# Windowed attention in a small language-model tower: the score product on 32x32 tiles, v placed by DMA, one gather per token row

### Which function is being tuned?

```python
base = emb_table[token_ids]
dom = domain_map[token_ids]
h = base
for d in range(8):
    mask = (dom == d)[..., None]
    h = h + 0.1 * mask * ((base @ W_exp[d].T) @ W_proj[d].T)
x = layernorm(h)
# 16 heads of 16 features; a query sees keys at distances
# that are multiples of 4, at or before it
q, k, v = (split_heads(x @ W.T + b) for W, b in ((Wq, bq), (Wk, bk), (Wv, bv)))
q = q / (4 * exp(beta))
ctx = softmax(q @ k.T + bias) @ v
h = h + ctx @ Wo.T + bo
x = layernorm(h)
logits = x @ Wg + bg
h = h + (x @ We + be) * max(softmax(logits))
```

### What does the change do?

The scores of a chunk are formed in one product instead of two, on 32x32 tiles: each quarter of the rows holds two heads, k is kept in two masked slots instead of four, and ScalarE writes those slots straight from PSUM, with the mask as the scale. v leaves PSUM in one activation into a plain tile, and SyncE issues 16 DMAs per chunk that spread it to the diagonal layout. The domain id is a 257th column of the gathered row, so the two gathers of domain ids are gone, and the row's gather is issued a step earlier. The gate's shift is folded into its exponential, the expert's mask is one operation instead of two, and GpSimd clears the v tiles at the start. The order of work within a step is changed on all engines; the loop stays as it was.

```diff
-        k_t = pair("k_t", [128, HALVES, CHUNK])
-        k_slots = pair("k_slots", [128, HALVES, 4, CHUNK])
-
-
-        v_diag = pair("v_diag", [128, 2, BLOCKS, 4, D_HEAD + 1, 4])
+        k_slots = pair("k_slots", [128, HALVES, 2, CHUNK])
+
+
+        v_sb = pair("v_sb", [128, 2, 4, QUAD_HEADS, D_HEAD + 1])
+        v_diag = pair("v_diag", [128, 2, BLOCKS, 4, QUAD_HEADS, D_HEAD + 1])
...
+            def spread_v(c):
+
+                sp.wait_ge(v_saved, c.k + 1)
+                stand_alone(sp, c)
+                wait_past(sp, ctx_done, c.k - 1)
+                if isinstance(c.k, int) and c.k < 2:
+                    sp.wait_ge(v_cleared, 4)
+                stand_alone(sp, c)
+                for b in range(BLOCKS):
+                    for u in range(4):
+                        sp.dma_start(v_diag[c.par][32 * u:32 * u + 32, :, b, u, :, :],
+                                     v_sb[c.par][32 * b:32 * b + 32, :, u, :, :]).then_inc(v_spread[c.par], 16)
...
             def step(chunk_of):
                 if (c := chunk_of(IDS_LAG)) is not None:
                     load_ids(c)
+                if (c := chunk_of(2)) is not None:
+                    spread_v(c)
...
-                    pool.indirect_dma_start(base[c.par][:, t, :], None, emb_table,
+                    pool.indirect_dma_start(base[c.par][:, t, :].bitcast(INT32), None, table,
                                             bass.IndirectOffsetOnAxis(id_sb[c.par][:, t:t + 1], 0))\
                         .then_inc(base_in[c.par], 16)
-                for t in range(2):
-                    pool.indirect_dma_start(dom_int[c.par][:, t:t + 1], None, domain_map,
-                                            bass.IndirectOffsetOnAxis(id_sb[c.par][:, t:t + 1], 0))\
-                        .then_inc(dom_in[c.par], 16)
 
             def cast_domains(c):
-                pool.wait_ge(dom_in[c.par], 32 * c.pair + 32)
+                pool.wait_ge(base_in[c.par], 32 * c.pair + 32)
...
+            gather(Chunk(0))
+            for p in range(2):
+                pool.memset(v_diag[p][:, :, :, :, :, :], 0.0).then_inc(v_cleared, 1)
+                pool.memset(v_sb[p][:, :, :, :, :], 1.0).then_inc(v_cleared, 1)
+            cast_domains(Chunk(0))
...
             def step(chunk_of):
-                if (c := chunk_of(4)) is not None:
+                if (c := chunk_of(3)) is not None:
                     shift_scores(c, 0)
+                    shift_scores(c, 1)
                 if (c := chunk_of(1)) is not None:
-                    cast_domains(c)
-                if (c := chunk_of(4)) is not None:
-                    add_output_bias(c)
-                    shift_scores(c, 1)
-                if (c := chunk_of(2)) is not None:
                     layernorm_scalars(0, c)
-                if (c := chunk_of(0)) is not None:
+                if (c := chunk_of(-1)) is not None:
                     gather(c)
                 if (c := chunk_of(1)) is not None:
+                    add_output_bias(c)
+                if (c := chunk_of(4)) is not None:
+                    layernorm_scalars(1, c)
+                if (c := chunk_of(0)) is not None:
                     save_expert_lo(c)
-                if (c := chunk_of(5)) is not None:
-                    layernorm_scalars(1, c)
+                if (c := chunk_of(-1)) is not None:
+                    cast_domains(c)
 
             run_steps(pool, step)
...
+                act.wait_ge(gate_max_done, c.k + 1)
                 wait_past(act, gate_sum_done, c.k - 1)
-                act.activation(gate_exp[c.par][:, :, :], gate_shift[c.par][:, :, :], ACT.Exp)\
-                   .then_inc(gate_exp_done, 1)
+                for t in range(2):
+                    last = act.activation(gate_exp[c.par][:, t, :], ps_ffn[:, t, DIM:], ACT.Exp,
+                                          bias=gate_max[c.par][:, t:t + 1])
+                last.then_inc(gate_exp_done, 1)
 
             def save_k(c):
+
                 act.wait_ge(k_done, c.k + 1)
-                wait_past(act, k_spread, c.k - 1)
+                if is_first(c):
+                    act.wait_ge(s_setup_v, 4)
                 for a in range(HALVES):
-                    last = act.activation(k_t[c.par][:, a, :], ps_k[:, a, :], ACT.Identity,
-                                          bias=bk_sb[:, a:a + 1])
+                    wait_past(act, scores_done[a], c.k - 1)
+                for a in range(HALVES):
+                    for i in range(2):
+                        last = act.activation(k_slots[c.par][:, a, i, :], ps_k[:, a, :], ACT.Identity,
+                                              scale=slot_mask[:, i:i + 1], bias=k_bias[:, a, i:i + 1])
                 last.then_inc(k_saved, 1)
...
-            def save_v_diagonal(c):
+            def save_v(c):
 
                 act.wait_ge(v_done, c.k + 1)
-                wait_past(act, ctx_done, c.k - 1)
+                wait_past(act, v_spread[c.par], 256 * c.pair)
                 if isinstance(c.k, int) and c.k < 2:
-                    act.wait_ge(v_diag_cleared, 2 * c.k + 2)
-                for b in range(BLOCKS):
-                    for u in range(4):
-                        last = act.activation(v_diag[c.par][32 * u:32 * u + 32, :, b, u, 0:D_HEAD, :],
-                                              ps_v[32 * b:32 * b + 32, :, 64 * u:64 * u + 64]
-                                              .rearrange("p t (d i) -> p t d i", i=4), ACT.Copy)
-                last.then_inc(v_saved, 1)
-
-            def exponentials(c, t):
-                act.wait_ge(scores_shifted[t], c.k + 1)
-                wait_past(act, probs_turned[t], c.k)
-                act.activation(probs[t][:, :, :], shifted[t][:, :, :], ACT.Exp).then_inc(exp_done[t], 1)
+                    act.wait_ge(v_cleared, 4)
+                act.activation(v_sb[c.par][:, :, :, :, 0:D_HEAD].rearrange("p t u i d -> p t (u i) d"),
+                               ps_v.rearrange("p t (m d) -> p t m d", d=D_HEAD), ACT.Copy).then_inc(v_saved, 1)
...
-            def spread_k(c):
-                dve.wait_ge(k_saved, c.k + 1)
-                for t in range(2):
-                    wait_past(dve, scores_done[t], c.k - 1)
-                for i in range(4):
-                    last = dve.tensor_scalar(k_slots[c.par][:, :, i, :], k_t[c.par][:, :, :],
-                                             slot_mask[:, i:i + 1], None, ALU.mult)
-                last.then_inc(k_spread, 1)
...
-            def score_product(c, t):
+            def score_product(c):
+
                 pe.wait_ge(q_saved, c.k + 1)
-                pe.wait_ge(k_spread, c.k + 1)
-                wait_past(pe, scores_masked[t], c.k)
-                if t == 0:
-                    pe.wait_ge(k_saved, c.k + 1)
-                else:
-                    pe.wait_ge(base_lo_saved, at_most_all(c.k + 3))
-                    wait_past(pe, h2_saved, c.k - 1)
+                pe.wait_ge(k_saved, c.k + 1)
+                for a in range(HALVES):
+                    wait_past(pe, scores_masked[a], c.k)
+                pe.wait_ge(base_lo_saved, at_most_all(c.k + 3))
+                wait_past(pe, h2_saved, c.k - 1)
                 stand_alone(pe, c)
 
-                for b in range(BLOCKS):
-                    cols = slice(t * TILE + b * BLOCK, t * TILE + (b + 1) * BLOCK)
-                    for u in range(4):
-                        rows = slice(64 * (u % 2), 64 * (u % 2) + 64)
-                        last = pe.matmul(ps_scores[t][32 * u:32 * u + 32, 4 * b:4 * b + 4, :],
-                                         q_t[c.par][rows, u // 2, cols],
-                                         k_slots[c.par][rows, u // 2, :, cols], start=True, stop=True)
-                last.then_inc(scores_done[t], 1)
+                for t in range(2):
+                    for b in range(BLOCKS):
+                        cols = slice(t * TILE + b * BLOCK, t * TILE + (b + 1) * BLOCK)
+                        m = 2 * (BLOCKS * t + b)
+                        for a in range(HALVES):
+                            for u in range(4):
+                                r = u ^ a
+                                rows = slice(32 * r, 32 * r + 32)
+                                last = pe.matmul(ps_scores[a][32 * u:32 * u + 32, m:m + 2, :],
+                                                 q_t[c.par][rows, a, cols],
+                                                 k_slots[c.par][rows, a, :, cols], start=True, stop=True)
+                            if t == 1 and b == BLOCKS - 1:
+                                last.then_inc(scores_done[a], 1)
 
             def context_product(c):
                 if is_first(c):
                     pe.wait_ge(s_setup_a, 2)
-                    pe.wait_ge(s_setup_v, 10)
-                pe.wait_ge(v_saved, c.k + 1)
-                for t in range(2):
-                    pe.wait_ge(probs_turned[t], c.k + 1)
+                    pe.wait_ge(s_setup_v, 11)
```

(167 more changed lines are left out.)

75 lines of the change are left out of this document (24 added, 51 removed).

### What did one profiled run look like?

One profiled execution on the slowest core, in us unless ns is written; L12 is line 12 of the kernel. 1 busy time (PEld: TensorE's weight loads), 2 busy tenths in 40 slices (PEclk: granted clock), 3 DMA queues, 4 the chain that ended last, 5 costly groups with the idle time before them and its releaser, 6 DMA issues.

```text
span 592.7 us, 20123 instructions
## 1 busy us (share of the span) xinstructions
PE 542.9 (92%) x7370; PEld 504.3 (85%) x7370; DVE 465.9 (79%) x1120; ACT 401.8 (68%) x1066; POOL 368.2 (62%) x552
## 2 busy tenths in 40 slices
PE   2579999999999988999799997999979999999973
PEld 2468999999999978999699997999979999999863
DVE  3668879888888886888878885789858889888873
ACT  3249787777877773777767785777747877777841
POOL 5467876667766773667756665666646676644330
PEclk9799999999999997999999998999989999999998
DMA  5000001110111011010111101011100111100011
GB/s 166 18 20 21 20 20 38 38 38 29 29 38 30 27 40 35 22 37 20 39 39 37 34 24 39 20 38 37 38 22 20 37 38 38 37 20 20 19 38 35
DMA packets 20989, 20.08 MB, mean 34 GB/s; under 512 B 8740, under 2 KB 18854, under 8 KB 20902
## 3 DMA queue, kind: packets, MB, share of 16 engines
q1 hardware_dynamic: 15782, 10.36, 5.7%
q0 software_dynamic: 5120, 8.43, 5.1%
HBM read 10.39 MB, written 8.39 MB: 32 GB/s over the span
## 4 chain that ended last, share of the span: by engine, by line
PE 74%; DVE 11%; issue 8%; ACT 4%; POOL 2%; DMA 1%; DVEq 1%; POOLq 0%; ACTq 0%
PE ps L774 27%; PE ps L763 20%; PE ps L861 10%; PE ps L880 10%; PE ps L752 7%; ACT v_diag L463 4%; DVE ln_raw L586 2%; DVE out_sb L685 2%; DVE ctx_lo L578 2%; DVE h L612 1%; POOL base L302 1%; DVE scores L636 1%; DMA dom_int<-domain_map,id_sb 1%; DVE ln_stat L591 0%; PE ps L798 0%
## 5 line engine op out<-in xcount | busy, mean ns | idle before, releaser
L463 ACT ACTIVATE v_diag<-ps 32x128 f32<-32x128 f32 x512 | 137.2, 268 | 5.6
L358 POOL TENSOR_TENSOR shifted<-scores,score_max 128x512 f32<-128x512 f32 x64 | 67.1, 1049 | 45.1 <-DVE score_max L642 43.7
L302 POOL DMA_INDIRECT base<-emb_table,id_sb x64 | 66.4, 1038 | 30.3 <-issue 27.7
L410 ACT ACTIVATE xn<-h,ln_shift,ln_rstd 128x256 f32<-128x256 f32 x128 | 69.8, 597 | 7.8 <-POOL ln_shift L333 4.8
L306 POOL DMA_INDIRECT dom_int<-domain_map,id_sb x64 | 60.7, 949 | 19.5 <-issue 19.5
L323 POOL TENSOR_TENSOR ln_var<-ln_stat,eps 128x2 f32<-128x2 f32 x64 | 13.2, 207 | 95.2 <-DVE ln_stat L591 94.3
L880 PE MATMUL ps<-v_diag,probs_t 128*32 128x68 f32 x2048 | 70.3, 304 | 0.0
L861 PE MATMUL ps<-k_slots,q_t 64*32 64x128 f32 x2048 | 69.0, 272 | 0.1
L880 PEld LDWEIGHTS ps<-v_diag,probs_t 128*32 128x32 f32 x2048 | 60.9, 126 | 4.7 <-issue 0.3
L861 PEld LDWEIGHTS ps<-k_slots,q_t 64*32 64x32 f32 x2048 | 51.9, 106 | 11.5 <-issue 7.3
L417 ACT ACTIVATE base_hi<-ps 128x512 fp32r<-128x512 f32 x32 | 19.2, 599 | 59.5 <-PE ps L752 59.5
(11 more groups left out here) (122 smaller groups left out, 1893.3 us busy)
## 6 DMA issues: line engine op xcount, KB each, us to landing
out<-out_sb SPq DMA_DIRECT2D x32, 256.0 KB, 2.2
base<-emb_table,id_sb POOLq DMA_INDIRECT x64
dom_int<-domain_map,id_sb POOLq DMA_INDIRECT x64, 2.3
id_sb<-ids SPq DMA_DIRECT2D x32, 1.0 KB, 1.8
w_exp_sb<-w_exp SPq DMA_DIRECT2D x1, 256.0 KB, 2.8
w_proj_sb<-w_proj SPq DMA_DIRECT2D x1, 256.0 KB, 3.0
wq_sb<-wq SPq DMA_DIRECT2D x1, 256.0 KB, 2.8
wk_sb<-wk SPq DMA_DIRECT2D x1, 256.0 KB, 3.3
```

Source lines behind the costliest of these rows:

```text
L302: pool.indirect_dma_start(base[c.par][:, t, :], None, emb_table, bass.IndirectOffsetOnAxis(id_sb[c.par][:, t:t + 1], 0))\
L358: pool.tensor_tensor(shifted[t][:, :, :], scores[t][:, :, :], score_max[t][:, :].unsqueeze(2).to_broadcast([128, 16, BLOCK]), ALU.subtract ...
L410: last = act.activation(dst[p][:, t, :], src[:, t, :], ACT.Identity, scale=L["rstd"][p][:, t:t + 1], bias=L["shift"][p][:, t:t + 1])
L463: last = act.activation(v_diag[c.par][32 * u:32 * u + 32, :, b, u, 0:D_HEAD, :], ps_v[32 * b:32 * b + 32, :, 64 * u:64 * u + 64] .rearrang ...
```

### What were the times without the change?

| | before |
|---|---|
| time, median of 3 | 595.5 us |
| profiled execution: span | 592.7 us |
| PE (matmul) busy | 542.9 us (92%), x7370 |
| PEld (weight load) busy | 504.3 us (85%), x7370 |
| DVE busy | 465.9 us (79%) |
| ACT busy | 401.8 us (68%) |
| POOL busy | 368.2 us (62%) |
| chain that ended last | PE 74%, DVE 11%, issue 8%, ACT 4%, POOL 2% |
| packets on the DMA queues q1 and q0 | 15782 and 5120 |

### What happened to the run time?

The kernel now needs 0.7% more time.

The changed kernel takes 601.0 us (median of six runs, 597.6 to 601.6) against 595.3 us: ratio 1.007, 95% interval 1.0044 to 1.0097. It is slower by a little, but clearly. The forecast was 572 us.

The account below looks back on a forecast made before the run. The prediction took TensorE to set the pace: the score product's 0.7 us per chunk saves 22 us over 32 chunks, perhaps a few us more at turns, start and end, less DMA latency, giving 572 us, range 548 to 612.

Parts of the forecast that it names:

- The score term: Score product on TensorE: 10 to 13 ns per instruction, one tile-shape change fewer (0.2 us); saves 0.7 us per chunk, 22 us.
- The alternative the forecast named: Score and context products on TensorE: issue limit near 32 ns, 2 us more per chunk, about 650 us; slower overall 0.22.
- The context term: Context product on TensorE: 34 ns for 68 columns read as streaming on one row group; no saving counted.
- The step that failed: TensorE in the loop: it sets the pace, so 0.7 us less work per chunk takes 22 us off the time.
- What the change takes from the other engines: ACT's v_diag evictions (4.3 us per chunk), DVE's k copies, POOL's domain gathers: said to lie mostly beside the PE chain.
- The v spread: 16 DMA issues on SP at 0.40 us, 6.4 us a step, landing before the next context product; over 1 us each would bound.
- Start, end and the turns of the loop: Where the chain leaves PE: perhaps a few us more come back, less the new DMA latency.

### Why was the prediction wrong?

**Main cause: TensorE runs out of instructions.** The change makes the two products of a chunk 1.4 us shorter on TensorE (scores from 2.02 to 1.61 us, context from 2.15 to 1.16 us), 45 us over 32 chunks. It does so with short instructions in one burst: 384 weight loads and matmuls of score and context stand together and are gone in 2.8 us. Instructions come in fetches of 16,384 bytes, one for about 250 recorded instructions in the mean, and TensorE goes on 2.4 us after a fetch has begun; at the rate of the burst 250 instructions last 1.8 us, an estimate. In three steps of four it stands still for 1.1 to 2.3 us in the middle of one of these products; these 24 holes add up to 41.5 us in the changed kernel, with 4.6 us more of waits in the feed-forward product behind. The kernel takes 601 us against 595. With the feed-forward product moved between the two products, and nothing else, the holes shrink to 13.4 us, and the kernel takes 577.0 us, 3.0% below the kernel before.

**A second cost came with a slower clock.** From one profiled execution to the other TensorE's idle time rose by 40.1 us (49.8 to 89.9 us), but its busy time fell by 33.0 us only, not by 45, so the span grew by 7.1 us. In the changed kernel the granted clock is at half speed for 55 us of the span, in the kernel before for 25 us, and six of the eight such stretches between 80 and 500 us follow a hole in the score product. At half speed the feed-forward product takes 2.94 us instead of 1.66. That 30 us more at half speed account for the missing 12 us is an estimate: they can cost 15 us at most, if work takes twice as long in them. That the holes bring the slower clock about is an inference from this order of events.

**The score term was too large.** The forecast took 0.7 us per chunk off, 22 us in all: 0.5 us by 10 to 13 ns per pair of weight load and matmul on four row groups, and 0.2 us for one change of tile shape fewer. The product fell from 2.02 to 1.61 us, 12.6 ns a pair, which is 0.4 us per chunk and 13 us in all; the 0.2 us shows in no row by itself. The alternative the forecast named, that a weight load with its matmul cannot be issued faster than every 32 ns (some 660 us by these terms, not the 650 it gave), is refuted for a stretch of 128 pairs.

**The context term was left out.** The forecast read the context product's 34 ns as the time that 68 columns must take, and so kept it at 2.15 us. It was the layout of v: elements 16 bytes apart. In the kernel before with only that changed, so that they lie side by side, the same instructions take 18 ns, and in the changed kernel that is 1.0 us of the 1.4 us saved. The Trainium skill, "SBUF — State Buffer", section "Door 1: The DMA port swizzle", says that SBUF has lines of 16 bytes and that every access that crosses to a new line pays a penalty. With elements 16 bytes apart every access is to a new line, and the 34 against 18 ns agree.

**The step that failed** is the one from "TensorE's work gets less" to "the time gets less". The forecast said that TensorE sets the pace and that the sum is that of the score product. It took the rate of a stretch of instructions from their work on the array and asked only whether single instructions could be issued that fast, not whether they could be brought that fast; a wait for instructions stood at nothing in the sum, and it measured 41.5 us in holes. TensorE's saving was twice the forecast one, 45 us instead of 22, and the time rose all the same. The sign of it was in the diff: TensorE's instruction count per chunk rises by 128 while the time in which they are used up falls, and the whole score product, not half of it, comes to stand beside the context product. The measured time lies inside the stated range, but no term of the forecast led there. The Trainium skill, "Runtime: NRT & Kernel Launch", section "Terms", says that an engine's instruction memory is refilled in blocks of 16 KiB; the packets of 16,384 bytes in this trace agree.

**What the change takes from the other engines was not beside the path.** The forecast said that ScalarE's 16 evictions of v, VectorE's copies of k and the gathers mostly cost nothing. With only the context product made faster in the kernel before, by the new layout of v, the time stayed at 597.2 us (ratio 0.999): a ring through VectorE, TensorE, ScalarE's evictions of v and VectorE again takes 16.6 us a step, as long as TensorE's own work did. Two limits were tied, and the chain in the loop of the kernel before ran over TensorE, since that came last by a little. So the faster context product gave nothing while the ring stood; that the broken ring would give nothing without the lighter TensorE follows from the tie, but no run shows it. In the changed kernel TensorE's waits between 80 and 500 us name no other engine.

**The v spread holds nothing up, though its issues cost more than forecast.** The 16 small DMAs per chunk that place v were taken at 0.40 us an issue, 6.4 us of a step. In the changed kernel SyncE's queue shows (start us, us, issue):

```profile
306.65 11.76 SPq L293 DMA_DIRECT2D v_diag<-v_sb  x16
...
322.87 11.37 SPq L293 DMA_DIRECT2D v_diag<-v_sb  x16
```

Sixteen of them take 11.4 to 11.8 us, 0.7 us each. They still fit in a step, and no wait of TensorE in that stretch names a DMA. The fetches are not delayed by them: in the changed kernel with v placed by ScalarE and no such DMAs TensorE went on 2.48 us after a fetch began, with them 2.43 us (medians).

**Start, end and the turns of the loop** were to give back a few microseconds. The first k product begins at 31.8 us instead of 30.1, and after the last one begins it takes 44.3 us to the end instead of 40.6; both are losses. One hole of 1.5 us within the context product falls in that last stretch. With the feed-forward product moved the two figures are 29.9 and 40.3 us, so neither loss belongs to the new products as such; the rest was not looked into. At the four turns between the loop's five rounds TensorE's waits did fall, from 13.4 to 8.7 us.

Three things stay open. Why a turn costs more with the feed-forward product moved (17.4 us of waits for four turns, 8.7 us in the changed kernel) is one. The record shows a pattern: a turn costs 1.5 to 2.2 us in the two kernels where the feed-forward product is the last before it, and 3.4 to 4.4 us in the four where a score or context product is, but no run tests this. The second is how much of the 41.5 us another order of the products could win back, since with the scores split in two as well the waits inside the products fell to 3.4 us (from 8.9), and the kernel still took 581.0 us. The third is what the new score product is worth alone, since no run has it without the rest of the change.
